# Sixteen gathers of a decoder's expert layer, spread over two phases and issued with waits between them

### What does this kernel compute?

```python
x = _layernorm(x + attn(x))                  # linear attention, running sum over the tokens
x = _layernorm(x + xattn(x, ctx_2048, mask)) # 16 heads, 1500 keys, quantised q and output projections
x = _layernorm(x + ffn(x))

def ffn(x):                                  # E = 8 experts, top 2, NS = 2048 sparse entries
    xt = x.reshape(-1, H)                    # 896 x 256
    logits = clip(xt @ gate_w.T, -50, 50)
    top_w, top_idx = top_k(logits, 2)
    rw = softmax(top_w)
    weighted = (softmax(expert_atom_weights) @ atoms) * sigmoid(importance)   # 8 x 2048
    rows, cols = mask_idx // H, mask_idx % H
    vals = einsum('tk,tks->ts', rw, weighted[top_idx])                        # 896 x 2048
    xg = xt[:, cols]                                                          # the gather
    contrib = segment_sum((xg * vals).T, rows, num_segments=H)
    return xt @ W.T + contrib.T
```

### What does the change do?

The loop beside the last batch issues ten gathers instead of sixteen, and the wait that the sixteenth had there is gone. Gathers 10 to 15 are issued in the feed-forward phase, in GpSimd's loop over its first eight low parts: two before the low part of step 0, two before that of step 2, two before that of step 3 (behind the last tile's result, which stands at the end of step 2). In the first half every even gather from 2 on first waits until the pair before it has landed. In the second half (h = 1) gather j odd, from 3 on, waits for the pair before its own, and j even, from 4 on, for the pair two before its own.

```diff
@@ -649,6 +649,7 @@
 
 
 XG_ROOM, XG_EARLY = 9, 3
+XG_BESIDE = 10
 
 
 def half_of(h):
@@ -681,6 +682,12 @@
 def gather_on_gpsimd(nc, pool, io, keep, h, j):
 
     e = expert_room(keep)
+    if j % 2 == 0 and j >= 2:
+        pair = j // 2 - (1 if h == 0 else 2)
+        if pair >= 0:
+            pool.wait_ge(keep["xg_in"][pair], 32 * (h + 1))
+    if j % 2 == 1 and h == 1 and j >= 3:
+        pool.wait_ge(keep["xg_in"][j // 2 - 1], 32 * (h + 1))
     nc.gpsimd.indirect_dma_start(e["xg"][j], None, io["x2T"][h], bass.IndirectOffsetOnAxis(ap=e["col_i"][:, j:j + 1], axis=0)
                                  ).then_inc(keep["xg_in"][j // 2], 16)
 
@@ -1097,14 +1104,12 @@
                 pool.wait_ge(unit_in_psum, units_before(last, 1))
                 nc.gpsimd.memset(shares_stack(keep, 0).bitcast(F32), 0.0).then_inc(keep["stack_cleared"], 1)
                 pool.wait_ge(keep["x2T_stored"][0], 16)
-                for j in range(NST):
+                for j in range(XG_BESIDE):
                     if j == XG_EARLY:
                         for p in range(NP):
                             pool.wait_ge(k_in[p], 16 * STACK * B)
                     if j == XG_ROOM:
                         pool.wait_ge(values_done, (B - 1) * NP + 2)
-                    if j == NST - 1:
-                        pool.wait_ge(scores_in_psum, (B - 1) * NP + 3)
                     gather_on_gpsimd(nc, pool, io, keep, 0, j)
 
             @block.tensor
@@ -1622,6 +1627,7 @@
 
 HIDDEN_AT = {1: [1], 2: [2], 3: [3], 7: [4, 5], 9: [6], 11: [7], 15: [8]}
 POW_AT = 2
+GATHER_AT = {0: [10, 11], 2: [12, 13], 3: [14, 15]}
 GAP_AT, SHARES_AT = 12, 13
 BACK_AT, COPY_AT, NORMALISE_AT = NST + 5, NST + 2, NST + 7
 POOL_UNTIL, POOL_FIRST, POOL_LAST = 8, (NST + 6, NST + 7, NST + 8, NST + 9), (NST + 11, NST + 13)
@@ -1715,6 +1721,8 @@
                         nc.gpsimd.tensor_tensor(prod_lo[:, n % BUFS], prod[:, n % BUFS], prod_hi[:, n % BUFS].bitcast(F32), ALU.subtract).then_inc(lo_pool, 1)
 
                 for n in range(POOL_UNTIL):
+                    for j in GATHER_AT.get(n, []):
+                        gather_on_gpsimd(nc, pool, io, keep, 0, j)
                     low(n)
                     if n == POW_AT:
                         result_on_gpsimd(nc, pool, keep, NT - 1)
```

### What does the profiler show before the change?

One profiled execution on the slowest core, in us unless ns is written; L12 is line 12 of the kernel. 1 busy time (PEld: TensorE's weight loads), 2 busy tenths in 40 slices (PEclk: granted clock), 3 DMA queues, 4 the chain that ended last, 5 costly groups with the idle time before them and its releaser, 6 DMA issues. The chain is left out here.

```text
span 812.9 us, 18338 instructions
## 1 busy us (share of the span) xinstructions
PE 741.6 (91%) x7341; PEld 622.6 (77%) x7341; DVE 511.5 (63%) x993; ACT 506.1 (62%) x846; POOL 225.2 (28%) x176
## 2 busy tenths in 40 slices
PE   5845789999999999999999999999999999977884
PEld 2434578788888888888888888888888888756673
DVE  3886665555665566656655665566556655784685
ACT  4404257676777667767776777677767676853333
POOL 1030340404050404131322223131404050053672
PEclk9775899999999999999999999999999999997898
DMA  9007968788777877887777778788877885572151
GB/s 242 33 1 244 214 175 202 166 203 172 190 174 198 197 169 171 192 202 162 188 171 190 166 191 170 186 170 200 179 186 170 200 179 111 117 201 71 59 148 46
DMA packets 59891, 134.19 MB, mean 165 GB/s; under 512 B 24936, under 2 KB 43080, under 8 KB 59720
## 3 DMA queue, kind: packets, MB, share of 16 engines
q1 hardware_dynamic: 55632, 124.31, 65.4%
q0 software_dynamic: 2048, 7.34, 3.3%
q10 hardware_dynamic: 2128, 1.38, 0.6%
HBM read 53.50 MB, written 5.57 MB: 73 GB/s over the span
## 5 line engine op out<-in xcount | busy, mean ns | idle before, releaser
L1303 ACT ACTIVATE probsT<-ps_T 125x448 f32<-125x448 f32 x376 | 190.8, 541 | 145.3 <-PE ps_T L1182 145.1
L1399 DVE CUSTOM_DVE_ANT_0 scores<-ps_scores,mask_sb 112x1500 f32<-112x1500 f32 x128 | 219.7, 1716 | 93.6 <-PE ps_scores L1158 87.6
L1291 ACT ACTIVATE scores<-scores,shift 112x1500 f32<-112x1500 f32 x128 | 197.0, 1540 | 12.7 <-DVE shift L1399 11.9
L1182 PE MATMUL ps_T<-ident,scores 112*128 112x112 f32 (+1 forms) x1536 | 194.5, 262 | 9.9 <-ACT probsT L1303 8.0
L1182 PEld LDWEIGHTS ps_T<-ident,scores 112*128 112x128 f32 (+1 forms) x1536 | 168.5, 145 | 44.0 <-ACT probsT L1303 26.5
L1146 PE MATMUL ps_proj<-wkvT,room 128*125 128x256 f32 x1152 | 161.8, 290 | 4.3 <-DVE v_sb L1382 4.3
L1139 PE MATMUL ps_proj<-room,wkvT 128*128 128x500 f32 x576 | 149.8, 406 | 8.6 <-DVE room L1486 8.4
L1074 POOL CAST room<-ctx_rows 128x1000 fp32r<-128x1000 f32 x45 | 45.9, 1019 | 403.2 <-PE ps_proj L1139 394.9
L1146 PEld LDWEIGHTS ps_proj<-wkvT,room 128*125 128x125 f32 x1152 | 143.3, 188 | 13.7 <-issue 7.9
L1139 PEld LDWEIGHTS ps_proj<-room,wkvT 128*128 128x128 f32 x576 | 106.3, 193 | 27.6 <-issue 8.7
L1158 PE MATMUL ps_scores<-k_stack,q_stack 96*112 96x500 f32 x384 | 117.2, 413 | 1.1 <-DVE shift L1399 1.1
(11 more groups left out here) (246 smaller groups left out, 494.0 us busy)
## 6 DMA issues: line engine op xcount, KB each, us to landing
k_stack<-room SPq DMA_DIRECT2D x384, 187.5 KB, 4.0
ctx_rows<-in_ctx SPq DMA_DIRECT2D x48, 500.0 KB, 5.6
mask_sb<-in_mask_BxSxS_ff SPq DMA_DIRECT2D x32, 328.1 KB
q_stack<-q_hi SPq DMA_DIRECT2D x32, 112.0 KB, 5.3
q_hi<-k_stack SPq DMA_DIRECT2D x4, 448.0 KB, 3.8
q_lo<-k_stack SPq DMA_DIRECT2D x4, 448.0 KB, 4.0
q_stack<-q_lo SPq DMA_DIRECT2D x16, 112.0 KB, 5.3
xT<-in_xT SPq DMA_DIRECT2D x2, 448.0 KB, 6.8
```

Source lines behind the costliest of these rows:

```text
L1182: last = nc.tensor.transpose(ps_T[0:wide, (TB * t + k) % 2, j * PN:(j + 1) * PN], scores[:, t % 2, key:key + wide], keep["ident"][0:PN, 0:PN])
L1291: nc.scalar.activation(scores[:, t % 2], scores[:, t % 2], ACT.Exp, scale=-1.0, bias=shift[:, t % 2:t % 2 + 1], accum_out=keep["sums"][:, ...
L1303: nc.scalar.activation(probsT[:, t % 2, k * TC:(k + 1) * TC], ps_T[0:LT, (TB * t + k) % 2, 0:TC * PN].rearrange("p (j n) -> p j n", j=TC), ...
L1399: nc.vector.tensor_tensor_reduce(out=split(scores[:, t % 2], NC), in0=ps_scores[0:PN, :, 0:LC], in1=split(mask_sb[:, a], NC), scale=-1.0, ...
```

### How fast was the old version?

| what | us |
|---|---|
| median of 3 runs (lowest, highest) | 817.35 (812.34, 817.41) |
| the profiled execution: time, span | 814.62, 812.9 |
| TensorE busy in the span | 741.6 (91%) |
| VectorE, ScalarE, GpSimd busy | 511.5, 506.1, 225.2 |

### What was predicted before the run?

GpSimd's issue order was taken to delay TensorE's scatters: about 6.3 us left of the slide after catching up, plus 2 us for the clock, about 8 us on a base near 816, giving 824 us, range 817.5 to 830.

### Did it help?

The edit cost 1.1% of the run time.

The changed kernel takes 826.84 us (median of 13 runs, 820.84 to 829.11), against 817.35 us before (13 runs, 812.34 to 820.4). The ratio is 1.0107, with a 95% interval of 1.0078 to 1.0135, or 6.4 to 11.0 us. The profiled execution has a span of 822.1 us, against 812.9.

The account below looks back on a forecast made before the run.

Parts of the forecast that it names:

- Nothing is lost beside the last batch, the tenth gather goes out near 736 us.: Beside the last batch: a waiting pair takes about 4.8 us, the tenth gather issued before the batch ends near 740 us.
- Gathers 14 and 15 ahead of the low part of step 3 make everything behind it 2.5 us later.: Feed-forward, first half: two issues cost 2.5 us, sliding the second half's first gather from 766.2 to about 768.7 us.
- Two gathers take 3.6 us under the new waits.: Second half: each odd gather waits for the pair before, 3.6 us for two from the fourth, the last issued near 795.3.
- The low part of step 22 slides by 7.6 us.: Second half: the low part starting at 788.68 us stands behind the last gather on GpSimd and slides by 7.6 us.
- first slide: Feed-forward, first half: delay from issuing gathers 14 and 15 before the low part at 756.26 us, put at 2.5 us.
- About 1 us is caught up behind it, and the half clock costs 2.: After TensorE's scatter at 790.17 us: some 1 us caught up, about 6.3 us left; low clock adds 0 to 5, put at 2.
- The way to the other side, fewer gathers in flight landing much sooner.: Second half: gathers land well below 3.2 us, shares copy earlier, time stays near 815 us; no chance of its own given.

### Why the forecast of about 8 us slower was right, and where its terms were off

The main cause, outright: the waits of the second half stretch the issue of its sixteen gathers from 19.4 to 29.1 us, and GpSimd, whose instructions run in program order, reaches the low part of step 22 only behind the last of them (the gather is issued at 797.01 us, the low part starts at 797.97). TensorE stands idle for 6.09 us before that step's scatter. With these waits alone in the old kernel the time rose by 0.95% (7.8 us); with everything but these waits it rose by 0.27%; with all waits kept but the low parts of steps 22 to 25 moved from GpSimd to VectorE it rose by 0.47%, and that wait was gone. The whole change costs 1.07% (8.8 us, 826.84 against 817.35 us in the medians).

- *Nothing is lost beside the last batch, the tenth gather goes out near 736 us.* It went out at 736.01. From the first gather to the start of the feed-forward it took 26.0 us before and 26.9 after, with 26.0 to 26.4 in five variants that issue the same ten gathers there and 26.7 in one with the old sixteen: no cost that stands out.
- *Gathers 14 and 15 ahead of the low part of step 3 make everything behind it 2.5 us later.* Counted from the start of the feed-forward, that low part came at 17.7 us instead of 15.3, TensorE's wait for it grew from 2.12 to 4.70 us, and the second half's first gather came 2.7 us later. In timed runs of the kernel without the second half's waits, moving just these two gathers behind the low parts took 2.5 us off the median (819.62 to 817.15 us, 12 runs each), and TensorE's wait was back at 2.12 us.
- *Two gathers take 3.6 us under the new waits.* This term was too small, and it is the step that was mis-sized. They took 3.96 us (six pairs from 773.23 to 797.01). Landing took 3.1 to 3.4 us, but another 0.75 us passed from the landing to the next issue, for which 3.6 us leaves 0.1 beside the 3.5 us of a landing. Over six such pairs that is 2.2 us. First to last gather: 26.6 us was forecast, 29.1 measured.
- *The low part of step 22 slides by 7.6 us.* In the timeline it slid by 9.3 us (788.68 to 797.97), and by 10.3 us counted from the start of the feed-forward, which is 2.7 us for the first slide, where 2.5 was put in, and 7.6 for the stretched gathers, where 5.1 was: most of that gap is the term above.
- *About 1 us is caught up behind it, and the half clock costs 2.* From the scatter of step 22 to the end it took 22.7 us before and 22.9 after; with 28 matmuls of no use added, so that TensorE was busy through the wait, it took 21.6. So by these single executions 1.1 us is caught up and the clock costs 1.3 us (the timed runs of that variant, 1.18% slower than before with an interval of 0.74 to 1.63%, don't show the gain): behind 6.09 us of idling the stretch from 799 to 804 us had a granted clock of 0.50, which is 1.2 GHz, and the four matmuls of a scatter took 1.86 and 1.70 us, against 0.98 at 1.00. The Trainium skill, in "TensorE: Matmul & The Clock Gate", section "What's actually happening", has two levels, 1.2 GHz after idling and 2.4 GHz when busy; the trace agrees, with 0.50 behind the idle time and 1.00 where it was filled.
- *The way to the other side, fewer gathers in flight landing much sooner.* They did not: 3.5 us in the median before, 3.3 after. The Trainium skill, in "DMA: Bandwidth & Descriptors", section "Anatomy of one DMA — SWDGE (gpsimd) path", gives a DMA a fixed part of about 2.0 us beside its bytes over 436 GB/s, which is an estimate of 2.5 us for the 229 KB of a gather; the trace agrees roughly, with 3.3 us from the start of the issue, 0.95 us of which is the issuing instruction. Nor did the small copy of the shares come sooner for TensorE, which waited 0.68 us for it before and 0.79 after.

The sum, about 8 us, came close to the measured 8.8 us (6.4 to 11.0), and the mechanism was the one described. That it came this close is in part luck: the slide was put 2.7 us too small and the clock 0.7 us too large, so with the measured sizes the same sum gives about 10 us. By timed runs of the parts it is 10.0 too, 7.8 us for the second half's waits and 2.2 us for the rest, which the intervals allow. The stretches of the profiled executions say 10.2 us for the feed-forward phase, against 9.2 between their spans: 1.0 us was made up by an earlier start of the phase, and the changed kernel's execution was 2 us ahead already when the first half's gathers began (713.09 against 715.04 us), where the change first acts. Whether the rest of the gap to 8.8 us is more than noise stays open.

### What carries over to other kernels?

A wait in the queue of an engine that works in order is paid by whatever stands behind it, here a low part 10.3 us later: before limiting how many transfers are under way, find the next compute instruction in that queue and the step that needs it. The gathers weren't made quicker by having fewer under way (3.5 us to land before, 3.3 after), so the limit set the rate: two gathers for each landing plus restart, 3.96 us, where two issues without a wait took 2.5. By these numbers some 2.8 gathers were under way on average before and 1.7 after (an estimate, landing time over the spacing of issues), so a limit of "at most three" was in fact a lower one, as each new pair waited for a landing. Where issues have to stand among compute on one engine, count both the issue and the distance between the computes: with the low part of step 22 put ahead of the last three gathers, and those of steps 23 and 24 ahead of the last, TensorE waited 1.48 and 2.56 us instead of 6.09, and the kernel was still 0.85% slower than before.

### What did the runs show that was not expected?

- From the landing of the awaited gather to the start of the next gather on GpSimd 0.75 us passed (788.38 to 789.13 in the chain that ended last, 0.74 to 0.75 in each of its five links, of which pieces of 0.50 and 0.18 us in which GpSimd waited for nothing that the profile shows); issues without such a wait left 0.30 us between them.
- The same code ran 2 to 3 us apart in the first part of the feed-forward, and the granted clock with which TensorE entered it differed. The stretch up to the second half's first gather took 25.2 us in the kernel before and 22.3 in the one with the second half's waits added, which has the same code there. The views of the first 9 us show the granted clock, 0.62 in the first and 1.00 in the second:

```profile
741.00:750.00 9.00, 8.33 (x38) 7.53 (x39) 3.81 (x10) 1.11 (x2) 2.75 (x3) 0.62 0.00 0
```

```profile
738.50:747.50 9.00, 8.03 (x52) 6.98 (x53) 6.42 (x14) 2.27 (x4) 3.68 (x4) 1.00 0.00 0
```

The changed kernel and the variant with the low parts of steps 22 to 25 on VectorE, which have the same code there too, took 28.0 and 25.9 us, with 0.62 and 1.00. That the clock makes the difference fits both pairs; no run set the clock apart from the rest. The columns are the window, its length, the busy time of TensorE, its weight loads, VectorE, ScalarE and GpSimd with their instructions, the granted clock, the DMA share and GB/s. One profiled execution can't settle a difference of 2 or 3 us in that stretch; the timed runs spread over 8 us in either kernel.
